# Four gate products of a convolution moved to VectorE, and a new common order of all engines (pre-norm block, 8 cores)

## The chip, the cores and the metric

One Trainium2 chip, all 8 of its cores, one launch. Cores 0 to 3 work on the first sequence of the batch and cores 4 to 7 on the second; nothing is exchanged between them. The metric is the device time of the slowest core in microseconds.

## The reference, cut to what matters

The input x is 2 x 1024 x 256. Two residual layers run over it, each with a layer norm ahead of it (256 wide, DI = 512, 16 heads of 128, 4 experts of 256, the best two of them taken).

```python
# layer 1: gated causal convolution, 4 taps
x_proj = jnp.einsum('btc,dc->btd', layernorm(x), w_in)
xi, gate = jnp.split(x_proj, 2, axis=-1)
xc = conv(xi, conv_w) + conv_b               # depthwise, along t
h = jax.nn.silu(xc) * D * jax.nn.silu(gate)
x = x + jnp.einsum('btd,cd->btc', h, w_out)
# layer 2: h = z + attention(layernorm(z)), out = h + moe(layernorm(h)),
# z = layernorm(x), with rope, a causal mask and a softmax; x = x + out
...
```

## The kernel before

**Tiling.** Each core computes the convolution layer and the keys and values of its whole sequence (1024 rows), and the queries, the rest of the attention and the experts for its own 256 rows. Activations of the convolution lie channels by rows: 4 blocks of 128 channels (`IB`), 2 halves of 512 rows (`HALVES`). A half of a block is one PSUM bank of 128 x 512 fp32. An fp32 product is made of three fp32r products (high by high, high by low, low by high), so each matrix is split into a high and a low part: ScalarE or GpSimd writes the high one (`x_hi`, `h_hi`), VectorE or GpSimd the low one (`x_lo`, `h_lo`).

**The convolution, step by step.** A step is called by its name, its number k and its unit; in this layer the unit is the half. Per half, in two pieces of 256 rows (k = 0 and 1): `stat`, `aggr`, `eps` (VectorE), `power` (GpSimd), `norm` (VectorE, L606, writes `a_xn`), `turn` (TensorE transposes, L698), `x_hi` (ScalarE, L524), `x_lo` (VectorE, L622). Then eight steps `in` (L735, 6 matmuls each, two for each of the four blocks: the even k give xi, the odd k the gate). Per block i = 4 x half + block: `rows` (ScalarE, L532 and L537: xi to SBUF, the bias and the last tap in place in PSUM), `tap0` to `tap2` (VectorE, L633, in place in PSUM), `silu` (ScalarE, L547, PSUM to `a_sx`), `gate` (ScalarE, L543, PSUM to `a_sg`), `gated` (GpSimd, L492, `a_sx` times `a_sg` into `a_hf`), `h_hi` (ScalarE, L550), `h_lo` (GpSimd, L495). After the four blocks of a half: `out` (TensorE, L748, 24 matmuls a step), `x2` (VectorE, L638 and L642). Then the same for the second layer norm: `z_aggr`, `z_eps`, `z_power`, `z_norm` (L606, writes `a_zn`), `z_turn` (L698), `h1_f` (ScalarE, L556), `h1_h` and `h1_l` (VectorE, L665 and L668), and `tokens`, a transpose back. GpSimd also splits the weights: `wo_lo` (L486) of the convolution, `qk_hi` and `qk_lo` (L234 and L238), `vo_hi` and `vo_lo` of the attention.

**The attention** runs over 8 pairs of heads with the steps `proj`, `swap`, `cos`, `sin`, `add`, `r_hi`, `r_lo`, `S_long`, `S_short`, maxima, exponentials, `T`, `p_hi`, `p_lo`, `U`, `V`, `W`. The experts follow and are written by hand.

**What sets the order.** One table, `AT`, gives every step a number; sorted by it, the steps are one common list, `ORDER`, and every engine walks through that list and issues those steps that are its own. So the numbers set only who stands behind whom on each engine. The waits are semaphores between steps. A second table, `BANKS`, says which of the PSUM banks 0 to 7 a step of TensorE writes; `released` names the semaphore that tells that the bank's last reader is done. For an even `in` that is `silu`, for an odd one `gate`.

```python
act.wait_ge(tap_done[2], i + 1)                    # silu
wait(act, gated, i - 1)
nc.scalar.activation(sx[:, i % 2, :], bank("in", 2 * k, g), ACT.Silu).then_inc(silu_done, 1)
```

## Time and profile before

| | us |
|---|---|
| median of 3 runs | 289.95 (288.29 to 290.01) |
| the profiled execution | 289.11 |
| its span on the slowest core, core 7 | 287.2 |
| the same on the fastest core, core 3 | 284.4 |

The span is the time from the first to the last instruction of a core, and the profiled execution's time is 1.9 us more than the longest span. The rows further down are of core 7 unless they say otherwise.

### The profile page before, as it was taken

To read this page: it belongs to the slowest core of one execution; us is meant where nothing else is said; L and a number is where in the kernel's file an instruction comes from. 1 tells how busy PE (TensorE), PEld (TensorE's weight loads), DVE (VectorE), ACT (ScalarE), POOL (GpSimd) and SP (SyncE) were. 2 spreads that over 40 slices of the span, in tenths; PEclk is the share of its full clock that TensorE was granted. 3 is DMA by queue.
4 is the path that set the end of the run, shared out by engine and by line. 5 is a ranking of instruction groups with operands and counts; after the bars stand their busy time and mean duration, and the time that the engine had idled before them with its cause. 6 is when DMAs were issued, how large, how long until landed. Compare 5 with 4: busy or idle time off the path is not lost.

```text
span 287.2 us, 4791 instructions; the slowest of 8 cores (284.4 to 287.2 us)
## 1 busy us (share of the span) xinstructions
PE 262.2 (91%) x1532; PEld 224.5 (78%) x1532; DVE 223.7 (78%) x495; ACT 193.0 (67%) x373; POOL 203.8 (71%) x252
## 2 busy tenths in 40 slices
PE   8396999596698999999999999999999999997996
PEld 6394887594576788867787989888888988997895
DVE  0879879789999998999869888689699874624585
ACT  2264796517999988899786688687689753611160
POOL 0148499923698989989975578776988978975331
PEclk9779799689999999999999999999999999999999
DMA  6991020010002020130220002001220024112001
GB/s 165 308 331 38 2 74 0 2 73 0 1 1 75 0 73 11 66 124 25 72 75 2 1 0 76 0 14 62 73 78 0 0 75 146 23 52 73 2 1 39
DMA packets 6497, 16.05 MB, mean 56 GB/s; under 512 B 1860, under 2 KB 2376, under 8 KB 6344
## 3 DMA queue, kind: packets, MB, share of 16 engines
q1 hardware_dynamic: 5752, 14.68, 15.4%
q10 hardware_dynamic: 720, 1.06, 1.4%
q8 instruction: 12, 0.20, 0.3%
q14 instruction: 13, 0.11, 0.1%
HBM read 15.48 MB, written 0.26 MB: 55 GB/s over the span
## 4 chain that ended last, share of the span: by engine, by line
PE 69%; DVE 15%; ACT 7%; issue 3%; POOL 3%; DMA 2%; ACTq 0%; DVEq 0%; POOLq 0%
PE psum L1084 16%; PE psum L1033 12%; PE psum L735 7%; PE psum L1047 6%; PE psum L1061 5%; PE psum L748 4%; PE psum L1097 4%; PE psum L1107 4%; PE psum L1053 3%; ACT b_swp L915 3%; DVE psum L981 2%; PE psum L1354 2%; DVE a_xn L606 2%; PE psum L1340 2%; DMA a_wi<-w_in_t_dram 2%
## 5 line engine op out<-in xcount | busy, mean ns | idle before, releaser
L915 ACT ACTIVATE b_swp<-psum,bias 64x512 f32<-64x512 f32 (+1 forms) x96 | 59.0, 614 | 7.7 <-DVE psum L981 4.9
L864 POOL TENSOR_TENSOR b_swp<-b_swp,rope 128x512 f32<-128x512 f32 x32 | 41.6, 1305 | 17.2 <-ACT b_swp L915 16.9
L1084 PE MATMUL psum<-b_probs_h,tok_l 128*128 128x512 f32 (+3 forms) x104 | 34.9, 335 | 0.0
L1084 PE MATMUL psum<-b_probs_l,tok_h 128*128 128x512 f32 (+3 forms) x104 | 34.8, 335 | 0.0
L1084 PE MATMUL psum<-b_probs_h,tok_h 128*128 128x512 f32 (+3 forms) x104 | 34.3, 330 | 0.0
L981 DVE TENSOR_TENSOR psum<-psum,b_swp 128x512 f32<-128x512 f32 (+1 forms) x48 | 28.4, 605 | 2.0 <-POOL b_swp L864 1.9
L1005 DVE TENSOR_TENSOR b_probs_l<-psum,b_probs_h 128x384 fp32r<-128x384 f32 x48 | 24.5, 549 | 5.0 <-ACT b_probs_h L950 4.8
L950 ACT ACTIVATE b_probs_h<-psum 128x384 fp32r<-128x384 f32 x48 | 21.2, 496 | 8.0 <-PE psum L1061 7.8
L974 DVE SCALAR_TENSOR_TENSOR psum<-psum,bias,rope 128x512 f32<-128x512 f32 x32 | 23.9, 752 | 3.3 <-ACT b_swp L915 3.3
L238 POOL TENSOR_TENSOR qk_l<-raw_qk,qk_h 128x512 fp32r<-128x512 f32 x20 | 25.8, 1298 | 0.2
L247 POOL TENSOR_TENSOR vo_l<-raw_vo,vo_h 128x512 fp32r<-128x512 f32 x20 | 25.6, 1288 | 0.1
L1033 PE MATMUL psum<-h_h,qk_h 128*128 128x512 f32 x64 | 21.3, 414 | 2.6 <-DVE h_l L668 1.3
L867 POOL TENSOR_SCALAR b_prob_long<-b_prob_long,b_rinv 128x1024 f32<-128x1024 f32 x16 | 17.9, 1123 | 6.8 <-DVE b_rinv L998 6.7
L985 DVE TENSOR_TENSOR b_k_l<-psum,b_k_h 128x512 fp32r<-128x512 f32 x30 | 19.9, 684 | 3.1 <-ACT b_k_h L928 2.8
L1084 PEld LDWEIGHTS psum<-b_probs_h,tok_h 128*128 128x128 f32 x104 | 19.6, 189 | 2.6 <-issue 0.3
L1061 PE MATMUL psum<-ident,b_prob_long 128*128 128x128 f32 x128 | 20.6, 275 | 0.9 <-issue 0.4
L928 ACT ACTIVATE b_k_h<-psum 128x512 fp32r<-128x512 f32 x30 | 17.4, 600 | 5.8 <-DVE psum L981 5.3
L1084 PEld LDWEIGHTS psum<-b_probs_l,tok_h 128*128 128x128 f32 x104 | 19.6, 189 | 2.0
L1084 PEld LDWEIGHTS psum<-b_probs_h,tok_l 128*128 128x128 f32 x104 | 19.6, 189 | 1.7
L989 DVE CUSTOM_DVE_ANT_0 psum<-psum,mask 128x1024 f32<-128x1024 f32 x16 | 19.7, 1230 | 1.6 <-PE psum L1047 1.4
L633 DVE SCALAR_TENSOR_TENSOR psum<-a_xi,a_par,psum 128x512 f32<-128x512 f32 x24 | 17.2, 752 | 4.7 <-ACT psum L537 4.2
L1009 DVE TENSOR_TENSOR b_mixed_l<-psum,b_mixed_h 128x512 fp32r<-128x512 f32 x16 | 11.0, 687 | 12.2 <-ACT b_mixed_h L954 12.2
(225 smaller groups left out, 774.3 us busy)
## 6 DMA issues: line engine op xcount, KB each, us to landing
raw_qk<-w_qk_dram SPq DMA_DIRECT2D x10, 512.0 KB, 3.7
raw_vo<-w_vo_dram SPq DMA_DIRECT2D x10, 512.0 KB, 3.7
a_wi<-w_in_t_dram ACTq DMA_DIRECT2D x4, 256.0 KB, 8.0
a_x<-x_dram SPq DMA_DIRECT2D x4, 256.0 KB, 7.2
rope<-rope_dram SPq DMA_DIRECT2D x1, 1024.0 KB, 14.3
mask<-mask_dram SPq DMA_DIRECT2D x1, 768.0 KB, 13.3
a_wo<-w_out_t_dram SPq DMA_DIRECT2D x1, 512.0 KB, 9.5
rope_own<-rope_own_dram SPq DMA_DIRECT2D x1, 256.0 KB, 14.4
```

The costliest lines, as they stand in the source:

```text
L238: self.nc.gpsimd.tensor_tensor(self.qk[u % 2][1][:, j], self.raw_qk[:, j], self.qk[u % 2][0][:, j], ALU.subtract).then_inc(self.qk_lo, 1)
L247: self.nc.gpsimd.tensor_tensor(self.vo(u)[1][:, j], self.raw_vo[:, j], self.vo(u)[0][:, j], ALU.subtract).then_inc(self.vo_lo, 1)
L735: ins = nc.tensor.matmul(bank(op, k, g)[:, cols], w[:, m, c, of, :], r[:, c, cols], start=(q + c == 0), stop=(q == 2 and c == DC - 1))
L864: nc.gpsimd.tensor_tensor(swp[:, k % 2, 0:n], swp[:, k % 2, 0:n], table(1, r), ALU.mult).then_inc(sin_done, 1)
L915: ins = nc.scalar.activation(swp[to, k % 2, 0:n], bank("proj", k, p)[of, 0:n], ACT.Identity, bias=sh.bias[of, int(r < 2), head:head + 1])
L950: nc.scalar.activation(turned_probs(0, p, j, c), bank("T", k, p)[:, 0:PIECE], ACT.Copy).then_inc(p_hi, 1)
L974: nc.vector.scalar_tensor_tensor(out=ps, in0=ps, scalar=sh.bias[:, int(r < 2), head:head + 1], in1=table(0, r), op0=ALU.add, op1=ALU.mult) ...
L981: nc.vector.tensor_tensor(ps, ps, swp[:, k % 2, 0:n], ALU.add).then_inc(added, 1)
L1005: nc.vector.tensor_tensor(turned_probs(1, p, j, c), bank("T", k, p)[:, 0:PIECE], turned_probs(0, p, j, c), ALU.subtract).then_inc(p_lo, 1)
L1033: ins = nc.tensor.matmul(out, weights.qk[p % 2][a][:, j, DC * int(r < 2) + c, :], rows[b][:, c, cols], start=(n + c == 0), stop=(n == 2 an ...
L1061: ins = nc.tensor.transpose(bank(op, k, p)[:, at * P:(at + 1) * P], prob[j][short][:, b * P:(b + 1) * P], sh.ident[:])
L1084: ins = nc.tensor.matmul(out[:, :, :, first:last], sh.tok[x][:, b, c * P:(c + 1) * P], group_probs(y, p, at + first, last - first), start= ...
```

## The change

The products `gated` of the odd blocks (i = 1, 3, 5, 7) go from GpSimd to VectorE. For them `silu` writes its result in place into the PSUM bank of the block, and VectorE multiplies that bank with `a_sg` into `a_hf`. The even products stay on GpSimd and read `a_sx`, whose two buffers they now have for themselves. The bank of an odd block's `in` comes free with the product (`gated_odd`), no longer with `silu`. And all of `AT` and `BANKS` is new (only a few lines of them are shown).

```diff
-    "norm": [[8.81, 10.71], [20.67, 21.32]],
+    "norm": [[9.27, 10.69], [18.66, 19.31]],
...
@@ released
         if op in ("in_first", "in"):
-            return (self.gate if k % 2 else self.silu), IB * u + k // 2 + 1
+            i = IB * u + k // 2
+            if k % 2 == 0 and i % 2:
+                return self.gated_odd, i // 2 + 1
+            return (self.gate if k % 2 else self.silu), i + 1
@@ gpsimd
             elif op == "gated":
-                pool.wait_ge(silu_done, i + 1)
-                pool.wait_ge(gate_out, i + 1)
-                wait(pool, h_lo, i - 1)
-                nc.gpsimd.tensor_tensor(hf[:, i % 2, :], sx[:, i % 2, :], sg[:, i % 2, :], ALU.mult).then_inc(gated, 1)
+                if i % 2 == 0:
+                    pool.wait_ge(silu_done, i + 1)
+                    pool.wait_ge(gate_out, i + 1)
+                    wait(pool, h_lo, i - 1)
+                    nc.gpsimd.tensor_tensor(hf[:, 0, :], sx[:, i // 2 % 2, :], sg[:, 0, :], ALU.mult).then_inc(gated[0], 1)
@@ scalar
             elif op == "silu":
                 act.wait_ge(tap_done[2], i + 1)
-                wait(act, gated, i - 1)
-                nc.scalar.activation(sx[:, i % 2, :], bank("in", 2 * k, g), ACT.Silu).then_inc(silu_done, 1)
+                xc = bank("in", 2 * k, g)
+                if i % 2 == 0:
+                    wait(act, gated[0], i // 2 - 1)
+                nc.scalar.activation(xc if i % 2 else sx[:, i // 2 % 2, :], xc, ACT.Silu).then_inc(silu_done, 1)
@@ vector
+            elif op == "gated":
+                if i % 2:
+                    dve.wait_ge(silu_done, i + 1)
+                    dve.wait_ge(gate_out, i + 1)
+                    wait(dve, h_lo, i - 1)
+                    nc.vector.tensor_tensor(hf[:, 1, :], bank("in", 2 * k, g), sg[:, 1, :], ALU.mult).then_inc(gated[1], 1)
```

**VectorE, from the second half's statistics to its `x_lo`.** In before (L633 are the taps, L606 the norms, L622 `x_lo`):

```order
L617 TENSOR_SCALAR a_wo<-a_wo,a_par 128x256 x4
L611 TENSOR_TENSOR a_wil<-a_wi,a_wih 128x512
L633 SCALAR_TENSOR_TENSOR psum<-a_xi,a_par,psum 128x512
L584 BN_STATS a_stats<-a_x 128x6 x2
L633 SCALAR_TENSOR_TENSOR psum<-a_xi,a_par,psum 128x512
L594 TENSOR_SCALAR a_vare<-a_mv 128x2
L633 SCALAR_TENSOR_TENSOR psum<-a_xi,a_par,psum 128x512
L589 BN_AGGR a_mv<-a_stats 128x2 x2
L633 SCALAR_TENSOR_TENSOR psum<-a_xi,a_par,psum 128x512
L594 TENSOR_SCALAR a_vare<-a_mv 128x2
L633 SCALAR_TENSOR_TENSOR psum<-a_xi,a_par,psum 128x512 x2
L606 TENSOR_SCALAR a_xn<-a_x,a_mv,a_rstd 128x256 x4
```

In the changed kernel (there L641 are the taps, L614 the norms, L630 `x_lo`, L648 the product):

```order
L625 TENSOR_SCALAR a_wo<-a_wo,a_par 128x256 x4
L641 SCALAR_TENSOR_TENSOR psum<-a_xi,a_par,psum 128x512
L602 TENSOR_SCALAR a_vare<-a_mv 128x2
L641 SCALAR_TENSOR_TENSOR psum<-a_xi,a_par,psum 128x512
L614 TENSOR_SCALAR a_xn<-a_x,a_mv,a_rstd 128x256 x4
L641 SCALAR_TENSOR_TENSOR psum<-a_xi,a_par,psum 128x512 x5
L630 TENSOR_TENSOR a_xtl<-psum,a_xth 128x2x256
L648 TENSOR_TENSOR a_hf<-psum,a_sg 128x512
L630 TENSOR_TENSOR a_xtl<-psum,a_xth 128x2x256
```

Six taps stood ahead of the second half's two norms (four instructions), now two do; and a product now stands between its two `x_lo`.

**GpSimd, the same place and on to the first `out`.** In before (L486 is `wo_lo`, L492 the product, L495 `h_lo`, L234 and L238 `qk_hi` and `qk_lo`):

```order
L234 TENSOR_SCALAR qk_h<-raw_qk 128x512 x2
L486 TENSOR_TENSOR a_wol<-a_wo,a_woh 128x512 x2
L481 TENSOR_TENSOR a_rstd<-a_vare,a_power 128x2 x2
L492 TENSOR_TENSOR a_hf<-a_sx,a_sg 128x512 x2
L238 TENSOR_TENSOR qk_l<-raw_qk,qk_h 128x512
L495 TENSOR_TENSOR a_hl<-a_hf,a_hh 128x512 x2
L492 TENSOR_TENSOR a_hf<-a_sx,a_sg 128x512 x2
L238 TENSOR_TENSOR qk_l<-raw_qk,qk_h 128x512
L495 TENSOR_TENSOR a_hl<-a_hf,a_hh 128x512 x2
```

In the changed kernel (there L486 is `power`, L491 `wo_lo`, L498 the product, L501 `h_lo`):

```order
L486 TENSOR_TENSOR a_rstd<-a_vare,a_power 128x2 x4
L491 TENSOR_TENSOR a_wol<-a_wo,a_woh 128x512
L234 TENSOR_SCALAR qk_h<-raw_qk 128x512 x2
L498 TENSOR_TENSOR a_hf<-a_sx,a_sg 128x512
L238 TENSOR_TENSOR qk_l<-raw_qk,qk_h 128x512 x2
L501 TENSOR_TENSOR a_hl<-a_hf,a_hh 128x512 x2
L498 TENSOR_TENSOR a_hf<-a_sx,a_sg 128x512
L501 TENSOR_TENSOR a_hl<-a_hf,a_hh 128x512 x2
L491 TENSOR_TENSOR a_wol<-a_wo,a_woh 128x512
```

The four powers stand first now, one product of each two is gone, and the second half of `wo_lo`, for which the first `out` waits too, is the last of these.

**TensorE, the transposes of the second half.** Before, they (L698) stand behind seven whole matmul groups of `in`, and one group of the first half behind them; now (L712) they stand behind five and three are left:

```order
L735 MATMUL psum<-a_xth,a_wih 128x512 x2
L735 MATMUL psum<-a_xtl,a_wih 128x512 x2
L735 MATMUL psum<-a_xth,a_wil 128x512 x2
L698 MATMUL psum<-ident,a_xn 128x128 x8
L735 MATMUL psum<-a_xth,a_wih 128x512 x2
```

```order
L749 MATMUL psum<-a_xth,a_wil 128x512 x2
L712 MATMUL psum<-ident,a_xn 128x128 x8
L749 MATMUL psum<-a_xth,a_wih 128x512 x2
L749 MATMUL psum<-a_xtl,a_wih 128x512 x2
L749 MATMUL psum<-a_xth,a_wil 128x512 x2
```

So `in` 5, 6 and 7 of the first half now fill the time between the transposes and the first `in` of the second half, where only `in` 7 did.

## Rows read from the trace of the kernel before

**Rows 1.** The page: span and busy time of each engine.

```profile
span 287.2 us, 4791 instructions; the slowest of 8 cores (284.4 to 287.2 us)
...
PE 262.2 (91%) x1532; PEld 224.5 (78%) x1532; DVE 223.7 (78%) x495; ACT 193.0 (67%) x373; POOL 203.8 (71%) x252
```

**Rows 2.** The view of the cores: span and mean granted clock.

```profile
core 3: 284.4 us, clock 0.982
...
core 7: 287.2 us, clock 0.970
```

**Rows 3.** Windows: length, busy time (instructions) of PE, PEld, DVE, ACT, POOL; clock, DMA.

```profile
24.00:30.00 6.00, 3.36 (x16) 2.54 (x15) 5.64 (x7) 1.78 (x4) 3.82 (x3) 0.87 0.01 1
...
50.00:56.00 6.00, 2.50 (x13) 2.17 (x13) 4.70 (x8) 2.40 (x6) 5.88 (x7) 0.69 0.01 3
...
72.00:96.00 24.00, 19.57 (x100) 15.08 (x99) 23.34 (x50) 22.78 (x44) 20.60 (x24) 1.00 0.06 23
...
115.00:265.00 150.00, 146.87 (x876) 127.06 (x877) 113.95 (x241) 107.44 (x213) 119.23 (x155) 1.00 0.14 50
```

**Rows 4.** Waits from 5 to 63 us: who waited for whom, total, times, longest.

```profile
PE psum L698 <- DVE a_xn L606: 7.0, 4, 3.2
...
PE psum L698 <- DVE a_zn L606: 3.8, 2, 2.3
```

**Rows 5.** The norms' line L606: duration in ns, shortest, median, longest; first and last start.

```profile
L606 DVE TENSOR_SCALAR a_xn<-a_x,a_mv,a_rstd x8: 405/413/1406, 9.7 to 27.0; 128x256 f32<-128x256 f32 x8
L606 DVE TENSOR_SCALAR a_zn<-a_x,a_mv,a_rstd x8: 401/412/1430, 50.1 to 66.8; 128x256 f32<-128x256 f32 x8
```

**Rows 6.** Timeline of VectorE and GpSimd around the second half's norms: start, us, what.

```profile
24.11 4.27 DVE L606 TENSOR_SCALAR a_xn<-a_x,a_mv,a_rstd 128x256 f32<-128x256 f32 x4
```

```profile
24.42 2.55 POOL L492 TENSOR_TENSOR a_hf<-a_sx,a_sg 128x512 f32<-128x512 f32 x2 [0.76 <-ACT a_sx L547]
26.93 1.31 POOL L238 TENSOR_TENSOR qk_l<-raw_qk,qk_h 128x512 fp32r<-128x512 f32 x1
32.01 2.56 POOL L495 TENSOR_TENSOR a_hl<-a_hf,a_hh 128x512 fp32r<-128x512 f32 x2 [3.77 <-ACT a_hh L550]
```

**Rows 7.** Timeline of TensorE at the same place: start, us, what, idle before.

```profile
22.38 0.62 PE L735 MATMUL psum<-a_xth,a_wih 128*128 128x512 f32 x2
...
25.99 0.63 PE L698 MATMUL psum<-ident,a_xn 128*128 128x128 f32 x4 [0.73 <-DVE a_xn L606]
28.53 1.09 PE L698 MATMUL psum<-ident,a_xn 128*128 128x128 f32 x4 [1.92 <-DVE a_xn L606]
...
31.92 0.62 PE L735 MATMUL psum<-a_xth,a_wih 128*128 128x512 f32 x2
```

**Rows 8.** Timelines of VectorE, GpSimd and TensorE around the second layer norm.

```profile
50.08 1.75 DVE L606 TENSOR_SCALAR a_zn<-a_x,a_mv,a_rstd 128x256 f32<-128x256 f32 x2
52.09 2.04 DVE L606 TENSOR_SCALAR a_zn<-a_x,a_mv,a_rstd 128x256 f32<-128x256 f32 x2 [0.26 <-POOL a_rstd L481]
```

```profile
50.09 1.27 POOL L492 TENSOR_TENSOR a_hf<-a_sx,a_sg 128x512 f32<-128x512 f32 x1
```

```profile
55.88 1.20 PE L748 MATMUL psum<-a_woh,a_hh 128*128 128x256 f32 x4
...
62.95 0.62 PE L1033 MATMUL psum<-h_h,qk_h 128*128 128x512 f32 x2
```

**Rows 9.** Groups from 13 to 63 us: busy time in us, mean ns of one, idle before.

```profile
L633 DVE SCALAR_TENSOR_TENSOR psum<-a_xi,a_par,psum 128x512 f32<-128x512 f32 x24 | 17.2, 752 | 4.7 <-ACT psum L537 4.2
L492 POOL TENSOR_TENSOR a_hf<-a_sx,a_sg 128x512 f32<-128x512 f32 x8 | 10.2, 1288 | 1.7 <-ACT a_sx L547 1.5 <-POOL vo_h L495 0.2
...
L537 ACT ACTIVATE psum<-psum,a_par 128x512 f32<-128x512 f32 x8 | 6.0, 752 | 0.0
...
L547 ACT ACTIVATE a_sx<-psum 128x512 f32<-128x512 f32 x8 | 4.6, 599 | 0.7 <-DVE psum L633 0.5
```

**Rows 10.** `x_lo`, L622, as in rows 5.

```profile
L622 DVE TENSOR_TENSOR a_xtl<-psum,a_xth x4: 678/686/692, 12.2 to 30.3; 128x512 fp32r<-128x512 f32 x4
```

More of the change, by code:

```diff
@@ L100 @@
-    "out": [[34.68, 37.52], [47.48, 50.32]],
-    "x2": [[38.13, 40.55], [50.51, 53.35]],
-    "z_aggr": [[39.63, 42.06], [52.64, 54.86]],
-    "z_eps": [[39.91, 42.34], [52.92, 55.13]],
-    "z_power": [[40.87, 44.72], [54.33, 55.88]],
-    "z_norm": [[42.8, 45.46], [55.2, 56.64]],
-    "z_turn": [[43.58, 44.02], [55.99, 57.42]],
-    "own_rows": [[42.23], [54.57]],
-    "h1_f": [[45.31, 46.89], [56.63, 58.06]],
-    "exp_load": [[48.28]],
-    "tokens": [[46.69, 55.17], [62.8, 70.01]],
-    "own_x2": [[43.01], [55.36]],
@@ new lines @@
+    "stat": [[5.94, 8.14], [9.95, 12.54]],
+    "wi_lo": [[11.33, 13.81, 14.82, 15.42]],
+    "aggr": [[6.73, 8.93], [14.41, 14.58]],
+    "eps": [[7.01, 9.2], [14.75, 17.76]],
+    "power": [[7.25, 9.94], [17.1, 18]],
+    "norm": [[9.27, 10.69], [18.66, 19.31]],
+    "turn": [[10.15, 11.47], [20.08, 20.52]],
+    "x_hi": [[11.12, 12.55], [22.91, 23.4]],
+    "x_lo": [[11.94, 13.21], [23.68, 25.13]],
+    "in_first": [[12.35, 13.76]],
+    "wo_scale": [[16.02]],
+    "in": [[14.46, 15.16, 15.87, 17.27, 18.68, 20.96, 22.37, 23.77], [25.18, 26.8, 28.21, 29.61, 31.02, 32.42, 33.83, 41.23]],
@@ new lines @@
+    "tap2": [[19.95, 23.02, 27.72, 28.38], [30.61, 33.43, 36.14, 38.37]],
+    "silu": [[21.93, 23.89, 28.72, 29.21], [34.27, 34.76, 38.28, 39.15]],
+    "gated": [[22.6, 24.52, 29.4, 31.27], [35.42, 35.54, 39.96, 44.07]],
+    "qk_lo": [[23.85, 25.1], [50.8, 65.46], [71.49, 74.58], [91.65, 100.57], [109.92, 119.44], [126.69, 135.55], [154.63, 155.88], [177.99, 190.62], [212.32, 213.57], [241.74, 250.46]],
+    "h_hi": [[25.54, 26.06, 30.96, 31.99], [36.75, 37.27, 41.28, 44.79]],
+    "h_lo": [[26.36, 27.61, 31.67, 32.92], [37.46, 38.71, 42.11, 45.51]],
@@ new lines @@
+    "out": [[35.61, 38.42], [46.85, 49.66]],
+    "x2": [[39.03, 41.43], [49.97, 52.67]],
+    "z_aggr": [[40.54, 42.93], [51.48, 54.18]],
+    "z_eps": [[41.2, 43.35], [52.25, 54.45]],
+    "own_rows": [[42.64], [53.41]],
+    "z_power": [[41.44, 44.09], [52.48, 55.19]],
+    "own_x2": [[43.43], [54.19]],
+    "z_norm": [[43.42, 44.83], [54.52, 56]],
+    "z_turn": [[44.2, 45.62], [55.84, 56.78]],
+    "h1_f": [[45.31, 46.26], [56.53, 57.43]],
+    "own_stat": [[45.48], [55.17]],
+    "tokens": [[46.37, 55.4], [62.13, 69.37]],
@@ L405, in conv_layer @@
     tap_done = [sem(f"tap_done{j}") for j in range(TAPS)]
-    silu_done, gated, h_hi, h_lo = banks.silu, sem("gated"), sem("h_hi"), sem("h_lo")
+    silu_done, h_hi, h_lo = banks.silu, sem("h_hi"), sem("h_lo")
+    gated = (sem("gated_even"), banks.gated_odd)
     out_done, x2_done = sem("out_done"), banks.x2
```

138 lines of the change are left out of this document (61 added, 77 removed), and 6 rows, old and new, of the table BANKS.

## The prediction, on record before the run

> **What bounds the kernel now.** I read the page first: TensorE is busy for 91% of the span and no other engine for more than 78% [rows 1], so the question is where TensorE is not busy. The windows answer it. From 115 to 265 us, the main part of the attention, it is busy 146.87 of 150 us [rows 3]: the same matmuls in another order can give at most 3.1 us there. From 72 to 96 us it idles 4.4 of 24 us, but there VectorE is busy for 23.34 and ScalarE for 22.78 [rows 3]: those two set the pace, and no instruction of theirs goes away. The rest of the idle time is in the convolution: 2.6 us from 24 to 30 us and 3.5 us from 50 to 56 us [rows 3]. The view of the waits names the cause of both: the transposes L698 wait for the norms L606, 7.0 us for the first layer norm and 3.8 us for the second [rows 4]. Core 7 is the slowest and core 3 the fastest, 2.8 us apart with clocks of 0.970 and 0.982 [rows 2]. I work on core 7.
>
> **Why the norms are late.** Half of it is a duration. A norm instruction takes 0.41 us in the median, but up to 1.41 and 1.43 us [rows 5]. The four of the second half took 4.27 us [rows 6]; four short ones, started 0.33 us apart as the engine does it, would take about 1.4 (an estimate: 4 x 0.41 less the overlap of some 0.08 each). So 2.8 us are lost. The long ones lie exactly where GpSimd has work: two products from 24.42 to 26.97 and `qk_lo` to 28.24, and the last norm ends at 28.38 [rows 6]. It is the same at the second layer norm: the pair at 50.08 took 1.75 us in place of 0.74, beside the product on GpSimd from 50.09 to 51.36 [rows 8]. I read it as one norm instruction for each GpSimd instruction: it cannot start while one runs. The other half is the queue: six taps (0.75 us each [rows 9], in part waiting for ScalarE) stand ahead of the norms on VectorE.
>
> The Trainium skill (SBUF — State Buffer, section "SBUF: two separate sides") states this as a rule: VectorE in a two-port mode and GpSimd take turns on one pair of SBUF ports, and the second blocks for the whole instruction of the first. By that rule the 2.8 us go with the GpSimd work that stands beside the norms, and a product read out of PSUM with one operand in SBUF takes no part in it; without it they stay, which is the slower rival below.
>
> **Part 1, the second half's transposes.** In the new order two taps stand ahead of the norms and the four powers come first on GpSimd. The first tap waits for `rows` of block 0, whose last instruction ends near 18.6 us in this trace; the matmuls of `in` before that are not moved. Two taps of 0.75 and the `eps` between them put the first norm at about 20.1 us, in place of 24.11 [rows 6]. GpSimd then has only a power of 0.7 us and `wo_lo` beside them, and `wo_lo` waits for ScalarE's `wo_hi`, which in the new order follows `rows` of block 1 and ends near 22. So the norms run alone, to 21.6. TensorE comes to the transposes after `in` 4, at about 22.4 (`in` 5 starts at 22.38 now [rows 7]), and finds them ready. The waits of 0.73 and 1.92 us vanish [rows 7], and `in` 5, 6 and 7 follow at once (1.36 us each, an estimate from the 4.5 us pace of rows 7 per three groups): TensorE is through with the first half at about 27.4.
>
> What is late next is `x_lo` of the second half. I walk the queues with 0.60 us for a step on ScalarE (0.75 with the affine part), 0.69 and 0.75 on VectorE and 1.29 on GpSimd [rows 9, 10], each step behind its queue and its wait. On ScalarE its two `x_hi` end at 26.4, behind `rows` of block 2, two gates and a `silu`; on VectorE the product of block 1 is now queued between the two `x_lo`, and it waits for the `silu` of block 1 on ScalarE, until 26.9. So: product 27.0 to 27.7, `x_lo` to 28.4 (0.69 each, below). The second pair of matmuls of `in` 0 starts at 28.4 and not at 32.4. **Gain up to here 4.0 us**, 0.6 of the new wait already taken off. `in` 7 also ran 2.65 us in place of 1.36 (28.53 plus the transposes, to 31.92 [rows 7]): the granted clock of that window was 0.87 [rows 3], half of 2.4 GHz for some 3 us, after TensorE had idled. If the low clock falls elsewhere anyway, 1.3 us of the gain go back; core 3 had the low level once less and still waited for its norms, so the greater part is not the clock's.
>
> **Part 2, up to the first `out`.** TensorE needs 0.9 us for the rest of `in` 0 and six times 1.36: ready at 37.5. But `out` waits for `h_lo` of block 3 and for the second half of `wo_lo`, both on GpSimd, in that queue: product of block 2 (its `silu` ends at 32.1) to 33.4, `h_lo` of block 2 to 35.8 (ScalarE writes `h_hi` only behind `rows`), `h_lo` of block 3 to 37.1, `wo_lo` to 38.4, each at 1.29 us [rows 9]. So `out` starts at 38.4 against 41.7 (31.92 plus seven groups, no gap between): **3.3 us**, 0.9 given back to GpSimd's queue.
>
> **Part 3, the product itself.** Four times 1.29 us leave GpSimd [rows 9]. VectorE gets four instructions that the trace does not show. The nearest is `x_lo`, one PSUM and one SBUF operand, 0.69 us [rows 10]; bounds are 0.60 (no instruction on 512 columns is shorter by much) and the tap's 0.75 [rows 9]. I take 0.69: 2.8 us more on VectorE, on the path only where an `x_lo` or a tap is behind it, which is counted above. `silu` into PSUM is not in the trace either: 0.60 us to SBUF, and 0.75 for the other function in place in PSUM [rows 9]. I take 0.60; the other end costs 4 x 0.15, of which at most 0.3 is on the path. The bank of an odd block is held for one product longer; the next user of such a bank comes five or more groups later, so nothing waits.
>
> The Trainium skill (ScalarE: Activation LUTs, section "Step-by-step: what each stage is for") calls PSUM the faster destination for ScalarE. The trace has only the slower row for it, with another function; by the page the term would be zero or a little below, by the row 0.3 us.
>
> **Part 4, the second layer norm.** From `out` on the chain is `out`, `x2`, `z_aggr`, `z_eps`, `z_norm`, `z_turn`, `h1_f`, `tokens`, then the second half's `out`, which also waits for the last `h_lo`. It starts 3.3 us earlier. GpSimd is two products shorter in it, and the pair of long norms at 50.08 lost 1.0 us, the next pair 1.3 (2.04 for 0.74 [rows 8]). In the new order the last product (on VectorE) lies between the two pairs, GpSimd has one power beside the first and, if it slips, the last `h_lo` beside the second. I count 1.5 of these 2.3 us as won. `out` of the second half then starts near 51.1 and not at 55.88 [rows 8], and `proj` near 58.2 and not at 62.95 [rows 8]. TensorE still idles some 4 us there, so the clock of 0.69 of that window [rows 3] stays. **Sum of parts 1 to 4: 4.8 us.**
>
> **Part 5, attention and experts.** The tables of the attention are all new, too, with the same instructions. TensorE has 3.1 us to win from 115 to 265 and nothing to win before while VectorE is at 97% [rows 3]. I take zero. The bounds are a gain of 1.5 us (half of that idle time) and a loss of 1.5 us (as many short waits again as there are now). The start is zero as well: the first norm now stands behind the second piece's statistics, which helps or hurts by up to 0.5 us according to when that piece of x lands.
>
> The sum against the profiled execution is 289.11 - 4.8 = 284.3. That execution was 0.8 us below the median of the runs; between the two bases I predict **284.5 us**.
>
> **The rivals.**
>
> A, my forecast: both waits for the norms go, 282.7 to 286.6 us.
>
> B, the gain is given back in the convolution. VectorE was busy 5.64 of 6 us beside the gap [rows 3] and gets 2.8 us more; GpSimd's queue ends later than TensorE already in part 2. If the four products are all on the path to `out` or `z_turn` (2.8 us), 2.0 of the 4.8 us remain, and if part 4 gives nothing besides, 0.5: 286.6 to 288.6. For it: every number after 28 us in my walk hangs on queues of three engines. Against it: three of the four stand where VectorE waits for `rows` anyway (4.7 us idle before taps [rows 9]).
>
> C, the new order of the attention also fills idle time there: 1.5 us more, and the low clock in part 1 goes: 281 to 282.7.
>
> D, slower. The long norms are not GpSimd's doing but come from their own reads of SBUF beside the loads and splits. Then they stay long wherever they stand. The place is VectorE's queue from 20 to 50 us: it keeps its 5.1 us of long norms, gets 2.8 us of products and up to 0.6 of slower `silu`, and passes them to both `turn`s: 3.4 us, 292.5. It decides from the point where the norms at 20 us, with GpSimd almost idle, still take over 1 us each. Against it speak the rows: the long instructions end with GpSimd's [rows 6, 8], and the short ones at the start are of the same line [rows 5].
>
> E, no change by the attention: an order that was worked out against noise leaves slack in the plan, and 4 us of new short waits from 72 to 265 us eat the gain, 289. TensorE's 98% there [rows 3] makes any misplaced step cost its whole length, but such a plan would have to be clearly worse than this one. That the change does nothing of what it says is excluded by the order shown above.
>
> **How the numbers follow.** A 0.62, B 0.17, C 0.08, D 0.06, E 0.07. The likeliest is A, 284.5. The range of 281.8 to 288.2 takes in A, B and half of C and leaves out about 0.17. A measurement of this kernel tells about 1%, 2.9 us, from no change, so faster means below 287.05: A, C and a good half of B, 0.80. Within 1%: the rest of B and most of E, 0.13. Slower by over 1%: D and a tail of E, 0.07.
>
> **What would show it.** In the profile of the changed kernel: the norms of the second half take under 0.45 us each and start near 20 us; the transposes after `in` 4 do not wait; the first `in` of the second half waits about half a microsecond for VectorE; `out` starts at 38 to 39 us and `proj` at 57.5 to 59; the product on VectorE takes 0.69 us and `silu` into PSUM 0.6; from 115 us on every window reads as before, 4 to 5 us earlier. I am wrong if the norms stay long, if `proj` starts after 60 us, or if the stretch from `proj` to the end is longer than the 224.2 us of before.

## The result and the profile after

The changed kernel takes **281.88 us** in the median (280.65 to 282.54, 4 runs), the kernel before, measured beside it, 289.38 us (288.29 to 290.01): a ratio of 0.974, 95% interval 0.969 to 0.979. That is 7.5 us less. The prediction was 284.5 us, 281.8 to 288.2; the measurement lies at its lower edge, outside the range of the forecast A (282.7 to 286.6). The direction and the cause of the late norms came out, the gain was sized too small: 4.8 us forecast, 7.5 measured, and two terms of part 4 failed. Ratios and intervals leave out executions in a slower state, in which one die is over 1% longer than the other at a lower granted clock. The profiled execution took 282.54 us, 2.1 us more than the span of its slowest core.

The page of the changed kernel, its first two rows, against [rows 1]:

```profile
span 280.4 us, 4787 instructions; the slowest of 8 cores (274.6 to 280.4 us)
...
PE 260.7 (93%) x1532; PEld 225.0 (80%) x1532; DVE 220.8 (79%) x499; ACT 192.0 (68%) x373; POOL 199.5 (71%) x248
```

The cores, against [rows 2]:

```profile
core 1: 275.5 us, clock 1.000
...
core 3: 274.6 us, clock 1.000
...
core 7: 280.4 us, clock 0.971
```

The cores now lie 5.8 us apart, in place of 2.8. Core 7 is 6.8 us shorter than before, the mean of the eight 8.7 us (277.2 for 285.9).

Windows of core 7 at the places of [rows 3], columns as there:

```profile
24.00:30.00 6.00, 5.85 (x25) 4.50 (x24) 5.84 (x10) 6.00 (x13) 5.88 (x5) 0.90 0.15 49
50.00:56.00 6.00, 5.12 (x51) 4.80 (x49) 5.32 (x15) 0.00 (x0) 3.40 (x4) 1.00 0.01 3
72.00:96.00 24.00, 22.22 (x117) 17.88 (x116) 23.11 (x50) 22.54 (x44) 22.98 (x30) 0.97 0.12 39
115.00:265.00 150.00, 145.69 (x880) 128.32 (x879) 110.14 (x238) 100.74 (x201) 115.92 (x148) 0.98 0.15 47
```

TensorE idles 0.15 us from 24 to 30 us where it idled 2.6, and 0.9 us from 50 to 56 where it idled 3.5. The clock there is 1.00 and was 0.69. The stages are earlier, too, so a window doesn't hold the same instructions as before; the steps below do.

The norms and the product on VectorE (duration in ns, shortest, median, longest), against [rows 5, 10]:

```profile
L614 DVE TENSOR_SCALAR a_xn<-a_x,a_mv,a_rstd x8: 398/407/408, 10.0 to 20.8; 128x256 f32<-128x256 f32 x8
L614 DVE TENSOR_SCALAR a_zn<-a_x,a_mv,a_rstd x8: 403/407/414, 45.6 to 58.5; 128x256 f32<-128x256 f32 x8
```

```profile
L648 DVE TENSOR_TENSOR a_hf<-psum,a_sg x4: 681/683/692, 26.1 to 46.3; 128x512 f32<-128x512 f32 x4
```

```profile
L555 ACT ACTIVATE a_sx<-psum x4: 603/610/643, 23.4 to 40.6; 128x512 f32<-128x512 f32 x4
L555 ACT ACTIVATE psum<-psum x4: 582/600/647, 25.4 to 41.7; 128x512 f32<-128x512 f32 x4
```

On core 7 no norm is long any more: 0.41 us at most, where the longest took 1.41 and 1.43. On cores 1 and 3 one of sixteen is: the last of the second half takes 1.37 us. The product takes 0.683 us. The `silu` takes 0.600 us into PSUM and 0.610 into SBUF.

The timeline of core 7 around the second half's norms, against [rows 6, 7]:

```profile
19.24 0.69 POOL L486 TENSOR_TENSOR a_rstd<-a_vare,a_power 128x2 f32<-128x2 f32 x1 [2.69 <-DVE a_vare L602]
...
19.86 1.38 DVE L614 TENSOR_SCALAR a_xn<-a_x,a_mv,a_rstd 128x256 f32<-128x256 f32 x4
...
21.35 1.30 POOL L491 TENSOR_TENSOR a_wol<-a_wo,a_woh 128x512 fp32r<-128x512 f32 x1 [1.43 <-ACT a_woh L533]
...
21.59 1.04 PE L712 MATMUL psum<-ident,a_xn 128*128 128x128 f32 x8
...
26.59 0.66 PE L749 MATMUL psum<-a_xth,a_wih 128*128 128x512 f32 x2
26.66 0.68 DVE L630 TENSOR_TENSOR a_xtl<-psum,a_xth 128x512 fp32r<-128x512 f32 x1
...
27.39 0.81 PE L749 MATMUL psum<-a_xtl,a_wih 128*128 128x512 f32 x2
```

Four norms in 1.38 us, with nothing beside them on GpSimd; all eight transposes at 21.59 without a wait (no bracket at the row's end); the first `in` of the second half at 26.59, for 31.92. Its second pair waits 0.15 us for the last `x_lo`.

The same around the second layer norm, against [rows 8]:

```profile
45.62 0.73 DVE L614 TENSOR_SCALAR a_zn<-a_x,a_mv,a_rstd 128x256 f32<-128x256 f32 x2
...
45.80 0.79 POOL L486 TENSOR_TENSOR a_rstd<-a_vare,a_power 128x2 f32<-128x2 f32 x1 [0.18 <-DVE a_vare L606]
46.27 0.68 DVE L648 TENSOR_TENSOR a_hf<-psum,a_sg 128x512 f32<-128x512 f32 x1
...
46.50 0.63 PE L712 MATMUL psum<-ident,a_zn 128*128 128x128 f32 x4 [0.82 <-DVE a_zn L614]
46.87 0.72 DVE L614 TENSOR_SCALAR a_zn<-a_x,a_mv,a_rstd 128x256 f32<-128x256 f32 x2
...
47.70 1.27 POOL L501 TENSOR_TENSOR vo_l<-a_hf,a_hh 128x512 fp32r<-128x512 f32 x1 [1.11 <-ACT a_hh L558]
...
47.74 0.63 PE L712 MATMUL psum<-ident,a_zn 128*128 128x128 f32 x4 [0.62 <-DVE a_zn L614]
...
48.67 0.63 PE L772 MATMUL psum<-ident,a_wi 128*128 128x128 f32 x4 [0.30 <-ACT a_wi L564]
...
49.11 0.71 PE L762 MATMUL psum<-a_woh,a_hh 128*128 128x256 f32 x4
```

```profile
56.26 0.73 PE L1047 MATMUL psum<-h_h,qk_h 128*128 128x512 f32 x2
```

Both pairs of norms are short, TensorE waits 0.82, 0.62 and 0.30 us where it waited 3.8 us in two pieces [rows 4], and the last `h_lo` on GpSimd comes 0.1 us behind the second. A power of GpSimd runs beside the norms (45.80 to 46.59) and doesn't lengthen them: the pair takes 0.73 us all the same. `out` of the second half starts at 49.11, for 55.88.

**How the kernels are compared below.** The times of whole kernels hang on the clock that the cores were granted. e1 to e4 ran in one session, where the kernel before had a mean clock of 0.85 to 0.89 on most cores and took 303.3 us; e5 to e8 in a second one (0.92 to 0.97, 295.4 us); e9 to e12 in a third (0.96 to 0.99, 288.8 us). The convolution comes before most of that difference. So I compare the starts of steps, each the mean of the eight cores in one profiled execution. A number in brackets is the step's index and the half or head pair; "end" is the start of the last W.

```
start of, us       before  e11   e10   e1    e12   e2    e9    after e8    e6    e5
norm (0, half 1)   23.7    21.4  23.5  22.9  21.0  19.8  19.3  19.3  19.2  22.5  19.1
in (0, half 1)     31.2    28.4  30.6  28.4  28.1  26.7  26.1  26.2  26.4  28.9  29.7
out (0, half 0)    41.3    39.3  41.1  39.2  38.9  38.1  36.9  37.0  37.4  39.2  40.3
z_norm (0, half 0) 49.6    47.6  49.3  47.8  47.6  46.8  44.8  44.9  45.7  47.7  48.8
out (0, half 1)    55.4    53.3  52.9  51.3  51.4  52.6  50.8  48.4  49.3  53.4  52.3
proj (0, 0)        62.4    60.2  59.1  57.8  58.0  61.2  59.2  55.6  57.0  59.2  59.6
proj (2, 0)        70.5    68.4  67.4  66.2  66.2  68.1  66.0  62.4  63.7  67.7  66.3
lengths, us
4 norms, half 1    4.26    2.35  4.25  3.29  2.35  1.50  1.86  1.62  1.50  4.25  4.73
4 norms, z, half 0 4.06    4.06  1.97  1.97  1.97  4.06  4.30  1.97  1.97  4.60  1.97
z_norm to out      5.79    5.73  3.65  3.53  3.75  5.78  6.03  3.49  3.54  5.67  3.49
out, half 1        7.12    7.01  6.35  6.68  6.84  7.10  6.94  5.79  6.27  5.92  5.86
proj (2, 0) to end 191.9   191.8 191.9 201.9 191.8 197.4 190.2 191.4 196.6 196.8 196.3
```

The lengths of the norms run from the start of the first to the end of the last of the four, with what stands between them. The changed kernel gains 5.0 us up to `in`, 7.0 up to `out` of the second half and 8.1 up to the third `proj`. e8 is the changed kernel once more. How far one execution can be trusted is seen where two kernels are the same up to a step: `in` (0, half 1) starts at 31.2 us in before, 30.6 in e10 and 30.0 in e4, and at 26.1 to 26.4 in e9, the changed kernel, e3 and e8. So a difference under 1 us between two starts decides little, and the 5.0 us up to `in` may be 1 us less. Lengths inside a stage are steadier: 5.73 to 5.79 us from `z_norm` to `out` in before, e11 and e2.

### The profile page after: what moved, and what is told of

Read it like the earlier page. It is cut to its first block, busy times and chain, and to the rows that moved or that the text cites. A ratio compares the mean times of both kernels' runs of the same rounds, so it can differ in the third digit from the quotient of the medians.

```text
span 280.4 us, 4787 instructions; the slowest of 8 cores (274.6 to 280.4 us)
## 1 busy us (share of the span) xinstructions
PE 260.7 (93%) x1532; PEld 225.0 (80%) x1532; DVE 220.8 (79%) x499; ACT 192.0 (68%) x373; POOL 199.5 (71%) x248
## 4 chain that ended last, share of the span: by engine, by line
PE 64%; ACT 10%; DMA 7%; POOL 7%; DVE 7%; issue 4%; SPq 0%; ACTq 0%; POOLq 0%; DVEq 0%
PE psum L1098 16%; PE psum L1047 10%; PE psum L749 7%; PE psum L1075 5%; PE psum L1061 5%; PE psum L762 4%; ACT b_swp L929 4%; DMA raw_vo<-w_vo_dram 3%; PE psum L1067 3%; PE psum L1111 3%; PE psum L1121 3%; DMA a_x<-x_dram 3%; PE psum L1368 2%; PE psum L1354 2%; POOL b_swp L878 2%
## 5 line engine op out<-in xcount | busy, mean ns | idle before, releaser
L238 POOL TENSOR_TENSOR qk_l<-raw_qk,qk_h 128x512 fp32r<-128x512 f32 x20 | 25.6, 1287 | 0.0
L1047 PE MATMUL psum<-h_h,qk_h 128*128 128x512 f32 x64 | 21.7, 421 | 1.6 <-DVE h_l L682 0.8
L1075 PE MATMUL psum<-ident,b_prob_long 128*128 128x128 f32 x128 | 21.2, 281 | 1.7 <-issue 0.8
L999 DVE TENSOR_TENSOR b_k_l<-psum,b_k_h 128x512 fp32r<-128x512 f32 x30 | 20.1, 683 | 2.1 <-ACT b_k_h L942 2.0
L946 ACT ACTIVATE b_prob_long<-psum,b_nmax 128x1024 f32<-128x1024 f32 x16 | 17.9, 1118 | 5.1 <-DVE b_nmax L1003 4.9
L243 POOL TENSOR_SCALAR vo_h<-raw_vo 128x512 fp32r<-128x512 f32 x20 | 12.3, 627 | 11.4 <-DMA raw_vo<-w_vo_dram 8.9
L1047 PE MATMUL psum<-h_h,qk_l 128*128 128x512 f32 x64 | 20.4, 401 | 0.0
L1047 PE MATMUL psum<-h_l,qk_h 128*128 128x512 f32 x64 | 20.4, 401 | 0.0
## 6 DMA issues: line engine op xcount, KB each, us to landing
a_wo<-w_out_t_dram SPq DMA_DIRECT2D x1, 512.0 KB, 11.1
```

What stands on the lines that cost most here:

```text
L238: self.nc.gpsimd.tensor_tensor(self.qk[u % 2][1][:, j], self.raw_qk[:, j], self.qk[u % 2][0][:, j], ALU.subtract).then_inc(self.qk_lo, 1)
L999: nc.vector.tensor_tensor(turned(1, j, r, p), bank("proj", k, p)[:, 0:width(r)], turned(0, j, r, p), ALU.subtract).then_inc(r_lo, 1)
L1047: ins = nc.tensor.matmul(out, weights.qk[p % 2][a][:, j, DC * int(r < 2) + c, :], rows[b][:, c, cols], start=(n + c == 0), stop=(n == 2 an ...
L1075: ins = nc.tensor.transpose(bank(op, k, p)[:, at * P:(at + 1) * P], prob[j][short][:, b * P:(b + 1) * P], sh.ident[:])
```

## The experiments

**The two parts of the change by themselves.** e1 has the changed code (products on VectorE) in the order of before; e2 has the code of before in the new order.

```diff
 e1, in the changed kernel (and all other rows of AT and BANKS in the same way):
-    "norm": [[9.27, 10.69], [18.66, 19.31]],
+    "norm": (its place in the order of before)
 e2, in the kernel before:
-    "norm": [[8.81, 10.71], [20.67, 21.32]],
+    "norm": (its place in the new order)
```

> The moved products and the new bank releases, with both tables (AT and BANKS) of the kernel before. If the gain comes from norms that no longer stand beside work of GpSimd (theory 1), this part alone gives a little: one GpSimd product less beside the second half's norms (1.3 us) and one less beside the second layer norm (1.3 us), minus 0.7 us twice for the product in VectorE's queue: 1 to 2 us faster than before, near 288. If the relief of GpSimd as such is the gain (theory 2), it is most of the 7.5 us: 283 or less. If the products on VectorE delay x_lo more than they free, it is slower than before.

> Both tables of the changed kernel, with all eight products on GpSimd as before. Theory 1: the norms of the second half still stand early and alone, so the greater part of the gain stays, 4 to 5 us, near 285; what is missing is the product on GpSimd beside the second layer norm. Theory 2: little stays, 288 or more, since GpSimd's queue up to the first out is 2.6 us longer.

e1 took 296.55 us against 303.32 of the kernel before in that session, ratio 0.981 (0.971 to 0.992); e2 took 299.56 us, with no interval. By the steps up to the third `proj` the products alone give 4.3 us and the order alone 2.4 us. Their places differ: the order brings the norms of the second half forward by 3.9 us and gains nothing at the second layer norm (5.78 us from `z_norm` to `out`, as before); the products gain 2.3 us there. Neither expectation had this right: for e1 theory 1 gave 1 to 2 us and theory 2 most of 7.5, and for e2 theory 1 gave 4 to 5 us, which are there at `in` (4.5) and not at the third `proj`. Added up, the parts give 6.7 us of the 8.1. Whether the rest needs both isn't shown, since six cores of e1 had a clock of 0.81 from 22 us on.

**The convolution's part and the attention's part.** e3 has the changed code and the new order up to the second `tokens` of the second half, then the order of before; e4 is the other way round.

```diff
-order = the new order
+order = new order up to ("tokens", 1, 1), then what is left in the order of before
```

> The changed kernel up to the last tokens step (moved products, new order and banks), and from there on the order and the banks of the kernel before. If the gain is the convolution's (theory 1) 6.5 to 7.5 us stay, 282 to 283. If the attention's new order carries 2 us or more of it (theory 3), 284 or more.

> The complement: the kernel before up to the last tokens step, and from there on the order and the banks of the changed kernel. Theory 1: no change that can be told, 289 within 1 us. Theory 3: 2 us or more faster, 287.5 or less.

e3 took 293.84 us, ratio 0.952 (0.944 to 0.961) to the kernel before at 303.32; that ratio says little, since the two executions of e3 that it counts met a clock of 0.98 and those of before a mean of 0.89. e4 took 306.55 us, 3 us more than the kernel before. Up to the third `proj` e3 keeps the whole gain (62.5 us, as the changed kernel at 62.4) and e4 has none of it (71.3). Behind it neither answers the question, and no expectation of either held. The two orders don't fit at the seam, as the view of the waits of e3 shows for TensorE on core 1 from 68 to 92 us (total, times, longest):

```profile
PE psum L1047 <- DVE b_q_l L999: 2.8, 1, 2.8
PE psum L1047 <- DVE b_probs_l L999: 2.7, 1, 2.7
```

Two `proj` (L1047) wait 2.8 and 2.7 us for `r_lo` (L999), the last reader of a PSUM bank; on core 1 of the changed kernel the waits for L999 from 60 to 92 us are 1.6 us in three pieces. From the third `proj` to the end e3 takes 197.9 us, 6 more than before. What the attention's order is worth comes from other rows. From the third `proj` to the end all cores of e9 and cores 0 to 3 of the changed kernel, with a clock of 1.00 in the window from 115 to 265 us, need 189.7 to 191.6 us, 190.4 in the mean; e10, e11 and e12 in the order of before need 191.8 to 192.1 on every core. So the new attention is some 1.5 us shorter where the clock is full. On cores 6 and 7 of the changed kernel it took 192 and 194 us, with a granted clock of 0.98 in the window from 115 to 265 us where the kernel before had 1.00.

**Is it GpSimd that makes the norms long?** e5 is the changed kernel with three products of an own tile on GpSimd beside the norms of the second half.

```diff
+                if (op, k, g) == ("power", 1, 1):
+                    for n in range(3):
+                        pool.wait_ge(noise_set, 1 + n)
+                        nc.gpsimd.tensor_tensor(noise[:], noise[:], noise[:], ALU.mult).then_inc(noise_set, 1)
```

> The changed kernel with three products of 128x512 of an own tile on GpSimd put in right behind its last power for the norms of the second half. The tile has no user. Theory 1 (a norm waits for a GpSimd instruction that runs): the four norms, 1.38 us together in the changed kernel, take 3.5 to 5 us, single ones up to 1.4 us, they end with the three products, and the first `in` of the second half starts 1 to 2.5 us later than in the changed kernel without them. Theory 2 (the length is the norms' own, from loads and splits beside them): the norms stay at 0.41 us each and only GpSimd's own queue (`wo_lo`, `qk_hi`) is later, by 3.9 us, which the first `in` of the second half doesn't see. Whole kernel: theory 1 slower by 1 to 3 us, theory 2 by at most 1.

The timeline of VectorE and GpSimd on core 7 of e5:

```profile
18.94 4.72 DVE L621 TENSOR_SCALAR a_xn<-a_x,a_mv,a_rstd 128x256 f32<-128x256 f32 x4
18.97 3.27 POOL L494 TENSOR_TENSOR a_noise<-a_noise 128x512 f32<-128x512 f32 x3
...
22.20 1.31 POOL L498 TENSOR_TENSOR a_wol<-a_wo,a_woh 128x512 fp32r<-128x512 f32 x1
```

Four norms take 4.72 us in place of 1.38, and they end with the fourth instruction of GpSimd (23.66 and 23.51). One norm for one GpSimd instruction of 128x512, as in [rows 6]: theory 1, and rival D is gone. The first `in` of the second half starts 3.3 us later than in e8, 0.8 more than I had allowed, and 2.6 of it are still there at the third `proj`. The one execution of e5 that counts took 291.96 us, those of e8 287.41 to 288.86; that is too few for an interval.

**What is the low clock worth?** e6 is the kernel before, order and all, with matmuls of no use in TensorE's waits.

```diff
-HEAT = {}
+HEAT = {("turn", 0, 1): 2, ("turn", 1, 1): 7, ("z_turn", 0, 0): 9, ("z_turn", 1, 0): 6}
```

> The kernel before with matmuls of no use (128x128, 0.2 us each at the high clock) on TensorE ahead of its waits for the norms: 2 and 7 ahead of the transposes of the second half, 9 and 6 ahead of those of the second layer norm. They end before the norms do, so nothing is later by them. Theory 1 (the low clock after a wait costs time of its own): the stretches at half clock at 28 us and at 53 to 59 us are gone, the norms are as late as before, and `proj` starts 1.5 to 2.5 us earlier than in the kernel before (0.5 to 1 us at the first `in` of the second half, 1 to 1.8 us at `out` of the second half): 1.5 to 2 us less in all. Theory 2 (as the prediction put it, the low clock falls anyway or hides in waits for other engines): no more than 0.5 us. If so, what the second part of the convolution gained above the prediction is all from the norms and the order.

Windows of core 7 of e6:

```profile
24.00:30.00 6.00, 5.82 (x36) 5.08 (x36) 5.83 (x7) 2.34 (x5) 3.31 (x3) 0.88 0.02 5
50.00:56.00 6.00, 5.68 (x51) 5.49 (x50) 4.47 (x8) 4.14 (x7) 5.79 (x7) 1.00 0.00 0
56.00:60.00 4.00, 4.00 (x33) 3.86 (x33) 3.93 (x11) 0.37 (x2) 1.27 (x2) 1.00 0.36 128
```

The norms are no shorter than before (4.25 and 4.60 us), and yet `out` of the second half runs through in 5.92 us in place of 7.12: 1.2 us, the same matmuls at 2.4 GHz and not, for the first half of them, at 1.2. On the mean of the cores the whole is 1.5 us shorter than the kernel before in that session (287.9 for 289.4), ratio of the times 0.988 (0.979 to 0.997). Theory 1. Of the 2.3 us at `in` of the second half I count no more than 1.1 to the clock, since its norms started 1.2 us earlier already, ahead of every added matmul. That start goes with an earlier low stretch, between 11 and 19 us: three cores of e6 have none and their norms start at 21.0 to 21.6 us; in the kernel before one core has none (22.3 us) and four have 6.8 us of it (23.8 to 24.6 us). Which of the two brings the other, these runs don't tell.

**The same in the changed kernel,** where a low stretch is left between 11 and 17 us. Beside it e8, the changed kernel as it is.

```diff
-WARM_UP = 10
-HEAT = {}
+WARM_UP = 14
+HEAT = {("turn", 1, 0): 3}
```

> The changed kernel with 14 matmuls in place of 10 at the start (up to the first transposes, at some 10.3 us) and three of no use ahead of the second transposes. Theory 1 (the low clock costs): the 3.4 us at half clock that most cores show between 11 and 17 us go, the first whole group of `in` starts up to 1.5 us earlier on those cores, and 0.5 to 1.5 us of it reach `in` of the second half; where another engine is the bound there (the taps), less: 0.3 to 1 us of the whole. Theory 2: the loads of x and of the weights set the pace up to 20 us, no change within 0.3 us.

> The changed kernel as it is, on the same chip as the three beside it, as the base for their steps. Expected 0.97 to 0.98 of the kernel before, and the same steps as before within 0.5 us: `in` of the second half at 26.2 us in the mean of the cores, `out` of the second half at 48.4, `proj` at 56.

e7 took 288.49 us and e8 288.37, ratios to the kernel before (295.37) of 0.977 (0.972 to 0.983) and 0.976 (0.968 to 0.985). No gain: `in` of the second half starts at 26.7 us in e7 and 26.4 in e8, though seven cores of e7 have no low stretch there and seven of e8 have one of 3.4 us. Theory 2, as far as the time goes; that it is the loads and VectorE which set the pace there, the run doesn't show. So this version is no faster than the changed kernel.

e8 holds a comparison that nobody planned. Windows of its cores 1 and 7:

```profile
50.00:54.00 4.00, 4.00 (x38) 4.00 (x37) 3.65 (x11) 0.00 (x0) 2.46 (x3) 1.00 0.00 0
```

```profile
50.00:54.00 4.00, 4.00 (x27) 4.00 (x26) 2.30 (x5) 0.60 (x1) 2.78 (x4) 0.69 0.02 4
```

Core 7 gets 27 matmuls done where core 1 gets 38. The three cores of e8 with the low stretch there (4, 6, 7) need 6.9 to 7.3 us for `out`, the others 5.7 to 5.9. One kernel, one execution: the low clock costs some 1.3 us at this place. In the changed kernel's own profile no core has it there, in e8 three of eight: it is no longer sure to come, and not sure to stay away.

**One product out of four.** e9 is the changed kernel with product 7 back on GpSimd, e10 the kernel before with product 7 alone on VectorE.

```diff
-                if i % 2:
+                if i in MOVED:      # e9: (1, 3, 5); e10: (7,), in the order of before
                     dve.wait_ge(silu_done, i + 1)
```

> The changed kernel with one of the four moved products, that of the last block (number 7), put back on GpSimd (its `silu` writes SBUF again). Products 1, 3 and 5 stay on VectorE, the order is the new one. Theory 1 (the second layer norm gains what the long norms of its first pair lost): from the first norm of that stage to the second half's `out` it takes 5 to 6 us in place of 3.6, `proj` starts 1.5 to 2.5 us later than in the changed kernel, and the single norms of the first pair take over 0.7 us in the mean. Theory 2 (the stage gained from VectorE's new order there): within 0.5 us of the changed kernel.

> The kernel before, order and all, with product 7 alone on VectorE. Theory 1: nothing changes up to the second layer norm (first `in` of the second half within 0.4 us of the kernel before in the mean of the cores), then the 5.8 us from the first norm of that stage to the second half's `out` become 3.5 to 4; the whole is 1.5 to 2.5 us faster, 0.99 to 0.995. Theory 2: the product takes VectorE 0.7 us ahead of the norms and no more than 0.7 us are won.

The timeline of core 7 of e9, then that of e10:

```profile
46.51 1.68 DVE L615 TENSOR_SCALAR a_zn<-a_x,a_mv,a_rstd 128x256 f32<-128x256 f32 x2
...
46.76 1.27 POOL L499 TENSOR_TENSOR a_hf<-a_sx,a_sg 128x512 f32<-128x512 f32 x1 [0.30 <-issue]
...
48.77 2.03 DVE L615 TENSOR_SCALAR a_zn<-a_x,a_mv,a_rstd 128x256 f32<-128x256 f32 x2 [0.59 <-POOL a_rstd L487]
48.77 1.26 POOL L502 TENSOR_TENSOR vo_l<-a_hf,a_hh 128x512 fp32r<-128x512 f32 x1
```

```profile
50.10 0.72 DVE L615 TENSOR_SCALAR a_zn<-a_x,a_mv,a_rstd 128x256 f32<-128x256 f32 x2
50.26 0.79 POOL L487 TENSOR_TENSOR a_rstd<-a_vare,a_power 128x2 f32<-128x2 f32 x1
50.74 0.68 DVE L649 TENSOR_TENSOR a_hf<-psum,a_sg 128x512 f32<-128x512 f32 x1
...
51.34 0.72 DVE L615 TENSOR_SCALAR a_zn<-a_x,a_mv,a_rstd 128x256 f32<-128x256 f32 x2
...
52.16 1.27 POOL L502 TENSOR_TENSOR vo_l<-a_hf,a_hh 128x512 fp32r<-128x512 f32 x1 [1.11 <-ACT a_hh L559]
```

Here is the mechanism that the prediction had only half of. On GpSimd the product lies beside the first pair of norms and holds the power of the second pair back; the `h_lo` that hangs on it then lies beside the second pair. On VectorE it stands between the pairs, and `h_lo`, which needs the product and then `h_hi` of ScalarE, comes 0.1 us behind the second pair. Both pairs are short for one moved product. e9 took 283.59 us, ratio 0.983 (0.979 to 0.987) to 288.82; e10 286.8 us, 0.994 (0.991 to 0.997). By the steps e9 loses 2.4 us at `out` and 3.6 at the third `proj`: the low clock is back too (0.50 in the window from 50 to 54 us on cores 1 and 7, and `out` runs 6.94 us). e10 wins 2.1 us from `z_norm` to `out` and another 0.8 in `out`. Of its 2.5 us at `out` 0.3 were there at `z_norm` already. Theory 1 in both, with a loss in e9 above the 1.5 to 2.5 us expected, as the low clock wasn't in that sum.

**The norms of the second half alone.** e11 is the kernel before with steps of the second half moved by hand (eight of them change their place; the text below says seven), e12 the same with the four products on VectorE.

The places moved, in the numbers of the table of before:

```diff
-    "turn": [[6.63, 10.13], [21.87, 22.32]],
-    "aggr": [[7.09, 9.45], [11.96, 18.35]],
-    "eps": [[7.37, 9.73], [17.63, 19.19]],
-    "power": [[7.6, 9.97], [19.32, 19.99]],
-    "norm": [[8.81, 10.71], [20.67, 21.32]],
+    "turn": [[6.63, 10.13], [18.95, 19.0]],
+    "aggr": [[7.09, 9.45], [11.96, 17.62]],
+    "eps": [[7.37, 9.73], [17.63, 17.64]],
+    "power": [[7.6, 9.97], [17.65, 17.66]],
+    "norm": [[8.81, 10.71], [17.67, 17.68]],
```

> The kernel before with seven steps moved by hand and nothing else: statistics, `eps`, powers and norms of the second half stand behind the second tap on VectorE and behind one `wo_lo` on GpSimd, their transposes behind `in` 4 on TensorE. All products stay on GpSimd. Theory 1: the norms start at 20 us and are short, TensorE doesn't wait for them, the first `in` of the second half starts 3 to 4.5 us earlier than in the kernel before (31.2 us in the mean), `out` 2 to 4 us earlier, and the low clock at 28 us goes; the second layer norm keeps its 5.8 us and its low clock, so 2 to 3 us in all. Theory 2 (all orders must fit, a part moved by hand meets new waits): under 1 us at `out`.

> The four products on VectorE and the seven steps moved by hand, everything else in the order of before: with 11 and the changed kernel it says how much the rest of the new order is worth. Theory 1: `out` of the second half starts 5 to 6.5 us earlier than in the kernel before, `proj` 2 some 6 us; the new order's remaining share is 1 to 2 us, most of it between the first and the third `proj`; ratio 0.975 to 0.985. Theory 2 (the new order as a whole makes the gain): more than 3 us short of the changed kernel.

e11 took 287.49 us, ratio 0.996 (0.994 to 0.998); e12 285.72 us, 0.989 (0.985 to 0.993). In e11 the norms start at 21.4 us and not at 20, and take 2.35: one `wo_lo` is left beside them. `in` of the second half gains 2.8 us (3 to 4.5 expected), `out` 2.0, and 2.1 remain at the third `proj`; the whole gains 1.3 us of the 2 to 3 expected. e12 gains 4.3 us there, where e10 and e11 together would give 5.2. It stays 3.8 us behind the changed kernel at that step, and by the ratios of 0.989 and 0.974 some 4.5 us in all: theory 2 was right for this one. About half of the gain, 3.8 of 8.1 us, needs the new order as a whole. By the steps 1.9 us of the 3.8 lie before `in` of the second half, 0.8 between `out` and `z_norm`, 0.3 from there to the next `out`, and 1.1 in that `out`, where the clock of e12 still drops (0.66 and 0.78 from 50 to 54 us on cores 1 and 7).

All eight cores of e12 drop there, though its norms of that stage are as short as in the changed kernel (1.97 us for the four). TensorE's waits differ. Core 1 of e12:

```profile
47.81 0.63 PE L712 MATMUL psum<-ident,a_zn 128*128 128x128 f32 x4 [1.48 <-DVE a_zn L614]
49.05 0.88 PE L712 MATMUL psum<-ident,a_zn 128*128 128x128 f32 x4 [0.61 <-DVE a_zn L614]
```

The first wait for the norms is 1.48 us in e12 on every core and 0.82 to 0.87 in the changed kernel, where no core drops. In e8 it is 0.54 to 0.83 and three cores drop all the same, in e10 1.07 to 1.28 and five do. So the low clock comes more often behind a longer wait, and a short one doesn't rule it out.

## Why the prediction was right or wrong

**The cause of the late norms: right.** They were long because of GpSimd (e5), and late because of the queue ahead of them (e11, e2). The Trainium skill (SBUF — State Buffer, section "SBUF: two separate sides") says that of a VectorE instruction in a two-port mode and one of GpSimd the second waits for the whole instruction of the first on their shared ports. For GpSimd's work on 128x512 the traces agree: 1.24 us for a norm in the mean on core 7 of e5, 0.41 in the changed kernel. For its powers (128x2) they don't: a norm beside a power of 0.79 us takes 0.41 us, and there the measurement decides.

**Part 1, up to `in` of the second half: right in kind, the gain 1.0 us too small.** The first norm was to start at 20.1 us and started at 19.86, the transposes were to be ready after `in` 4 and didn't wait. The second pair of `in` 0 was forecast for 28.4 us and came at 27.39: TensorE was through with the first half at 26.59 and not at 27.4, and the last `x_lo` ended at 27.34 and not at 28.4. The part that I left open ("if the low clock falls elsewhere anyway") came out on the good side: at 28 us there is no stretch at 1.2 GHz. On cores 4 to 7 a clock of 0.81 took its place (core 7: 0.81 from 28 to 34 us, TensorE busy all the time).

**Part 2, `out` at 38.4 us: 37.72.** On core 7 the 0.9 us for GpSimd's queue did not come; TensorE went into `out` without a wait, but it had lost time on the way to the clock of 0.81: `in` to `out` took 11.1 us for 9.8 before. On the cores at full clock part of the queue's price is there. Core 1:

```profile
36.63 0.71 PE L762 MATMUL psum<-a_woh,a_hh 128*128 128x256 f32 x4 [0.38 <-POOL a_wol L491]
```

So the wait for `wo_lo` was rightly seen, 0.4 us and not 0.9, and on core 7 the slower clock hid it. In the mean of the cores `out` starts 4.3 us earlier, for 3.3 forecast.

**Part 3, the product and `silu`: right.** 0.683 us against 0.69, 0.600 against 0.60, and the bound of 0.75 for `silu` into PSUM played no part. The Trainium skill (ScalarE: Activation LUTs, section "Step-by-step: what each stage is for") calls PSUM the faster destination; the trace agrees by 0.01 us.

**Part 4, the second layer norm: here the prediction failed, in two terms.** The first is "I count 1.5 of these 2.3 us as won". All of it was won: 5.79 us from `z_norm` to `out` became 3.49. I had counted the power beside the first pair and let `h_lo` slip beside the second. The power costs a norm nothing, and `h_lo` hangs on the product between the pairs. The second is "TensorE still idles some 4 us there, so the clock of 0.69 of that window stays". TensorE waits three times there on core 7, 1.7 us in all and never long in one piece, and the clock stays at 2.4 GHz on all eight cores of this execution, which e8 shows to be in part luck; `out` runs 5.79 us in the mean for 7.12, 1.3 us that the sum didn't have. In the mean of the cores, 1.0 us had come more than forecast up to the first `out`, and 0.4 between it and `z_norm` (7.9 us for 8.3), which no term had. These are the terms by which the convolution gained more: 4.8 + 1.0 + 0.4 + 0.8 + 1.3 = 8.3, against 8.1 measured at the third `proj`. I had set down the first `proj` as the mark; it stands behind `own_rows` and a wait of its own in the new order (0.9 us), so the gain shows in full only at the third. On core 7 `proj` starts at 56.26 us, ahead of the 57.5 to 59 that I had given.

**Part 5, the attention: zero, with bounds of 1.5 each way.** On cores with a full clock it won some 1.5 us, at the edge. On the slowest core it lost: core 7 is 8.1 us ahead at the third `proj` and 6.8 at the end, with a clock of 0.98 for 1.00 before from 115 to 265 us. The time is that of the slowest core, so the loss counts. Without it the result would probably have lain below the range, so it is luck that 281.88 us is inside: the convolution gained 3.3 us more than forecast, and the clock of the attention took part of that back. Whether the new order brings that lower clock or only met it, no run shows. From the first `proj` to the end core 7 took 224.1 us, for the 224.2 beyond which I had called the forecast wrong.

**The rivals.** B, the gain given back in the convolution, is refuted by the steps. C was the nearest: the measured time lies in its range of 281 to 282.7 us, though not by its terms. The low clock in part 1 did go, but more came from the clock of the second layer norm, which C didn't name. D is refuted by e5. E is refuted by 191.4 us from the third `proj` to the end, for 191.9 before. The 0.8 for faster stood; the range ended only just below the median, because I had put the clock term on the losing side alone and half of C outside.
